# A third take of scores for VectorE in every third head, and a rearranged preparation of keys and queries

## The chip, the cores and the metric

The kernel runs on one core of one Trainium2 chip. The metric is the device time of one execution in microseconds. Engines are called TensorE (PE in the profile, PEld its weight loads), VectorE (DVE), ScalarE (ACT), GpSimd (POOL) and SyncE (SP, which issues most DMAs).

## The reference

A macaron block on x of shape (1, 2048, 128), all in float32:

```python
x = x + 0.5 * ffn(layernorm(x), Wr, Wg, Wu, Wd)      # 9 experts of width 352, top 2, weights renormalised
x = x + attn(layernorm(x), ...)                      # 16 heads of 8, queries and keys = content part + RoPE part
x = x + 0.5 * ffn(layernorm(x), Wr, Wg, Wu, Wd)
...
attn = jnp.einsum('bhqd,bhkd->bhqk', query, key) / scale
attn = jax.nn.softmax(attn, axis=-1)
out = jnp.einsum('bhqk,bhkd->bhqd', attn, value)
return out.reshape(b, s, d_model) @ Wo_w + Wo_b
```

So each of the 16 heads needs 2048 x 2048 exponentials, and the products before and behind them have only 8 columns of content.

## The kernel before

The block runs as one program of five parts: first FFN (0 to 120 us), its combine with the norm and the preparation of keys, queries and values (to 173), the attention loop (to 620), the output projection and the second FFN (to 740), and its combine and the stores.

**Attention loop** (attention_tensor, attention_scalar, attention_vector). The scores of a head are 16 key tiles of 128 rows by 4 chunks of 512 queries, 64 units; a *take* is two units (TAKE = 2), so a head has 32 takes, numbered 0 to 31. Scores live in three pairs of PSUM banks (BUFS = 3): take t uses pair t % 3. TensorE computes take t + 3 at step t, and waits there (taken) until take t has left its banks. Most takes are exponentiated by ScalarE (exps, L1429) into a ring of six takes, EXP. Two takes of each head, 4 and 7 (DVE_TAKES), are VectorE's: it copies the scores to U (copy_scores, L1461) and forms the exponentials with a chain of eight operations (powers, L1471 to L1478) on U, POW and EV, each 2,048 columns wide. TensorE multiplies values by exponentials in groups of four units, one for each query chunk (values, L1384), on four separate sets of 32 columns of the array; ORDER gives after which step each group is issued. The units of VectorE's two takes make up the group OWN at step 26, their counterparts the group REST at step 8. A whole value product of a head accumulates in one bank (V_BANK: bank 6 for heads r = 0 and 2 of three, bank 7 for r = 1). VectorE transposes it (finish, L1486), divides by the sum of the exponentials (divide), copies the values of a later head (head_values), and all its instructions run in the order written in head(): finish of the head before, copy of take 4, divide, head_values, copy of take 7, powers. Three heads (r = 0, 1, 2) make a body; bodies n = 0 to 4, and then head 15 alone.

Each engine executes its instructions in order. A wait is on a semaphore: score counts takes computed, exped and score_copied takes released, pv value groups done, pow_step the steps of the chains, o_copied transposes.

**Preparation** (prepare_tensor, prepare_vector, prepare_scalar, prepare_gpsimd, attention_sync). There are eight units u: four chunks of 512 columns, for keys (u even) and queries (u odd). For each, TensorE makes three products (prepare_product, L1024), VectorE mixes them with the RoPE factors (L1114, L1115, L1117), GpSimd adds the two halves (L1162; for the last unit VectorE does, L1124), ScalarE casts the leading part (L1098) and squares (L1101), GpSimd subtracts to get the rest (L1164; the last on VectorE, L1130), and SyncE writes the two parts to DRAM, from where head by head they are loaded back in the layout of the loop. The parts have two buffers. TensorE adds up squares (norm), VectorE finds the largest (L1134) and raises a flag (safe) on which all engines wait, as with large scores another route would be taken. prepare_values makes the value products of a chunk (L1028), VectorE adds the bias (L1127). The first head's queries are loaded by load_q and two DMAs at L1286 straight from the parts of the last unit.

**Combine** (combine_tensor, combine_vector). When the last scatter of expert outputs has landed (y_done), SyncE loads them back in eight pieces; TensorE multiplies each by a diagonal of weights onto x (L958), VectorE adds the other half (L967). keep_warm and the loop at L953 are products of zeros, whose result nobody reads or which add nothing.

## Time and profile before

| | us |
|---|---|
| median of 3 runs | 762.01 (761.47 to 763.6) |
| the profiled execution, its own time | 764.01 |
| its span | 762.2 |
| mean granted clock of TensorE, share of 2.4 GHz | 0.978 |

The profile covers one execution. "Busy" is the time in which an engine executes; register, branch and semaphore instructions don't count. The timeline merges neighbouring instructions of the same line (x8 is eight of them); the bracket behind a row is the idle time ahead of it, and what ended it. A matmul on float32 data shows as two records, so a group of four value products is x8 and a take x2 (its two products run with float32r data). A granted clock of 1.00 is 2.4 GHz, 0.50 is 1.2 GHz.

### The profile page before, as it was taken

Reading aid. Unit: us, or ns where it says so; the run is one execution under the profiler, and the core shown is the slowest. Engines: PE = TensorE matmul, PEld = TensorE weight load, DVE = VectorE, ACT = ScalarE, POOL = GpSimd, SP = SyncE. Lnnn points to the kernel's source line nnn. Section 1 sums busy time; section 2 is a strip of 40 time slices with the busy share of each in tenths; the row PEclk is TensorE's granted clock in tenths of the full one; section 3 lists DMA queues with packets and bytes.
Section 4 is the critical chain, followed back from the end, with each engine's and each line's share of the span. In section 5 each row is a group of like instructions: output and inputs, shape, how many; then the busy total and the mean of one; then the engine's idle time right before and its main releaser. Section 6 shows DMA issues by size and latency. Waiting matters only on the chain.

```text
span 762.2 us, 15006 instructions
## 1 busy us (share of the span) xinstructions
PE 720.5 (95%) x5070; PEld 356.4 (47%) x5071; DVE 445.4 (58%) x613; ACT 624.5 (82%) x895; POOL 202.7 (27%) x194
## 2 busy tenths in 40 slices
PE   8899997988999999999999999999999998999976
PEld 4599986432222222222222222222222235799965
DVE  5622222866596587678669569669559648422212
ACT  6588850547999999999999999999999976488830
POOL 6477772360000000000000000000000001577770
PEclk9999998997999999999999999999999999999996
DMA  9333313153101001001101100100100001111115
GB/s 298 112 95 117 97 50 129 37 163 109 64 18 43 29 16 43 35 9 42 37 9 39 41 15 29 42 21 21 42 0 0 1 1 56 35 51 50 47 49 172
DMA packets 24949, 43.19 MB, mean 57 GB/s; under 512 B 4474, under 2 KB 16222, under 8 KB 23944
## 3 DMA queue, kind: packets, MB, share of 16 engines
q1 hardware_dynamic: 19144, 31.24, 12.6%
q0 software_dynamic: 4608, 8.93, 3.6%
q10 hardware_dynamic: 1152, 2.46, 0.9%
q8 instruction: 25, 0.41, 0.2%
q14 instruction: 20, 0.16, 0.1%
HBM read 30.74 MB, written 12.32 MB: 56 GB/s over the span
## 4 chain that ended last, share of the span: by engine, by line
PE 66%; ACT 9%; issue 8%; DMA 6%; POOL 5%; DVE 4%; SPq 1%; ACTq 1%; POOLq 0%; DVEq 0%
PE PS L1384 27%; PE PS L1357 19%; PE PS L752 10%; ACT shared L1429 7%; PE PS L761 5%; POOL y_dram L886 2%; DMA y_dram<-shared,idx 2%; DMA shared<-xn_dram,idx 1%; DMA shared<-y_dram 1%; POOL shared L1164 1%; PE PS L537 1%; PE PS L958 1%; PE PS L744 1%; DMA q_dram<-shared 1%; POOL shared L1162 1%
## 5 line engine op out<-in xcount | busy, mean ns | idle before, releaser
L1429 ACT ACTIVATE shared<-PS 128x1024 f32<-128x1024 f32 x480 | 443.5, 1107 | 8.1 <-PE PS L1357 7.0
L1384 PE MATMUL PS<-shared,vslot 128*32 128x512 f32 x1920 | 257.2, 608 | 0.1
L1357 PE MATMUL PS<-qslot,kslot 64*128 64x512 f32 x1024 | 204.6, 463 | 6.8 <-ACT shared L1429 6.7
L1357 PEld LDWEIGHTS PS<-qslot,kslot 64*128 64x128 f32 x1024 | 86.5, 185 | 249.3 <-ACT shared L1429 243.1
L1678 POOL TENSOR_TENSOR X<-X,bo_rows 128x128 f32<-128x128 f32 x16 | 28.7, 1796 | 411.4 <-PE PS L1357 411.4
L1477 DVE SCALAR_TENSOR_TENSOR XNT<-XNT,cosT 128x2048 f32<-128x2048 f32 x48 | 112.2, 2338 | 1.6
L752 PE MATMUL PS<-xgT,wcur 128*128 128x128 f32 x864 | 109.5, 276 | 1.9 <-ACT xgT L803 1.8
L860 DVE TENSOR_TENSOR hidT<-PS,sg 128x384 f32<-128x384 f32 x72 | 40.2, 558 | 115.7 <-PE PS L752 65.8
L752 PEld LDWEIGHTS PS<-xgT,wcur 128*128 128x128 f32 x864 | 101.8, 191 | 2.8 <-issue 2.8
L879 POOL DMA_INDIRECT shared<-xn_dram,idx x72 | 69.8, 969 | 46.1 <-DVE idx L675 24.8
L1486 DVE STREAM_TRANSPOSE sg<-PS 128x512 f32<-128x512 f32 x16 | 11.5, 717 | 116.9 <-PE PS L1384 116.9
L886 POOL DMA_INDIRECT y_dram<-shared,idx x72 | 71.7, 996 | 21.9 <-issue 13.1
L811 ACT COPY wcur<-Wgu 128x704 f32 x72 | 55.8, 778 | 23.0 <-DVE woff L682 13.7
L1384 PEld LDWEIGHTS PS<-shared,vslot 128*32 128x32 f32 x1920 | 38.0, 108 | 70.1 <-issue 68.5
L761 PE MATMUL PS<-Wd,hidT 128*128 (+1 forms) x432 | 60.2, 275 | 0.1
L761 PEld LDWEIGHTS PS<-Wd,hidT 128*128 128x128 f32 (+1 forms) x432 | 53.9, 191 | 0.5 <-issue 0.5
L1461 DVE TENSOR_SCALAR cosT<-PS 128x1024 f32<-128x1024 f32 x32 | 39.2, 1224 | 8.2 <-PE PS L1357 7.7
L596 PE MATMUL PS<-zeros_b 128*128 128x512 bf16 x122 | 35.2, 414 | 4.6 <-DVE tri_p L644 1.3
L817 ACT ACTIVATE sg<-PS 128x384 f32<-128x384 f32 x72 | 35.0, 486 | 4.1 <-PE PS L752 3.6
L1472 DVE SCALAR_TENSOR_TENSOR cosT<-sinT,cosT 128x2048 f32<-128x2048 f32 x16 | 36.7, 2292 | 0.6
L1475 DVE SCALAR_TENSOR_TENSOR XNT<-cosT 128x2048 f32<-128x2048 f32 x16 | 36.7, 2292 | 0.5
L1478 DVE SCALAR_TENSOR_TENSOR XNT<-XNT,sinT 128x2048 f32<-128x2048 f32 x16 | 36.7, 2292 | 0.5
(180 smaller groups left out, 503.7 us busy)
## 6 DMA issues: line engine op xcount, KB each, us to landing
kslot<-k_dram SPq DMA_DIRECT2D x30, 256.0 KB
shared<-y_dram SPq DMA_DIRECT2D x16, 256.0 KB, 5.4
qslot<-q_dram SPq DMA_DIRECT2D x31, 128.0 KB
xn_dram<-XN ACTq DMA_DIRECT2D x4, 512.0 KB, 5.1
k_dram<-shared SPq DMA_DIRECT2D x4, 512.0 KB, 3.0
q_dram<-shared SPq DMA_DIRECT2D x8, 256.0 KB, 2.8
Wgu<-in_L_ffn_Wg SPq DMA_DIRECT2D x1, 1584.0 KB, 10.0
Wgu<-in_L_ffn_Wu SPq DMA_DIRECT2D x1, 1584.0 KB, 13.6
```

The source lines that it names most:

```text
L752: last = nc.tensor.matmul(PS[:, bank, n * P:(n + 1) * P], wcur[:, r % WEIGHTS, half, n * P:(n + 1) * P], xgT[:, r % 2, :], start=True, sto ...
L761: last = nc.tensor.matmul(PS[:, Y_BANK[r % 2], 0:D], hidT[0:w, r % 2, n, :], wd[0:w, bass.ds(off + n * D, D)], start=(n == 0), stop=(n == ...
L811: nc.scalar.copy(wcur[:, j % WEIGHTS, :, 0:F], w[:, bass.ds(off, 2 * F)].rearrange("p (g n) -> p g n", g=2)).then_inc(s.wcur, 1)
L860: nc.vector.tensor_tensor(hidT[:, r % 2, :, :].rearrange("p n t -> p (n t)"), PS[:, UP_BANK[r % 2], 0:HC * P], sg[:, r % 2, :], ALU.mult). ...
L879: nc.gpsimd.indirect_dma_start(xg[:, j % RING, :], None, xn_dram[f], bass.IndirectOffsetOnAxis(idx[:, 0, j:j + 1], 0)).then_inc(s.xg[j % F ...
L886: nc.gpsimd.indirect_dma_start(y_dram[f], bass.IndirectOffsetOnAxis(idx[:, 1, j:j + 1], 0), yt[:, j % RING, :], None, bounds_check=NO_ROW ...
L1357: last = nc.tensor.matmul(PS[:, TAKE * (t % BUFS) + j, :], kslot[rows, r, kt * P:(kt + 1) * P].bitcast(F32R), qslot[rows, r, c_ // RG * CH ...
L1384: last = nc.tensor.matmul(PS[32 * c_:32 * c_ + 32, V_BANK[r], :], weights, powers, start=(at == 0), stop=(at == NT - 1))
L1429: nc.scalar.activation(EXP[:, u:u + TAKE, :], PS[:, b:b + TAKE, :], ACT.Exp, scale=LN2).then_inc(exped, 1)
L1461: nc.vector.tensor_scalar(U[:, k * TAKE * CH:(k + 1) * TAKE * CH], PS[:, b:b + TAKE, :].rearrange("p b n -> p (b n)"), LOWEST, None, ALU.m ...
L1472: step(2, nc.vector.scalar_tensor_tensor(U, POW, -MAGIC, U, ALU.add, ALU.subtract))
L1477: step(8 - k, nc.vector.scalar_tensor_tensor(EV, EV, HORNER[k], U, ALU.add, ALU.mult))
```

## The change

In the loop:

- In head r = 1 of each three, VectorE takes a third take, 24 (the first half of key tile 12). After its chain for takes 4 and 7 has ended, it copies the scores into the first half of POW and runs a second chain of eight operations, 1,024 columns wide, on the halves of POW and EV; before the fourth operation, the first that writes EV, it waits for the value group OWN.
- ScalarE leaves take 24 out there (SCALAR lists what it does); the ring's places stay as they were.
- The value group of tile 12 becomes two: REST3 (chunks 2 and 3, ScalarE's) at the old place, and LATE3 (chunks 0 and 1, VectorE's) at step 5 of the next head, behind that head's group 1.
- In head r = 2, VectorE copies take 4 first, and then finishes head r = 1 (which waits for LATE3), divides, copies values and copies take 7.
- Behind the first three takes, and behind each of the next two, TensorE gets three zero products.

In the preparation: the parts have three buffers; the value products of chunks 2 and 3 go behind the norms of units 6 and 7, to banks 6 and 7, and their additions on VectorE follow there, the last behind the flag; the sum of unit 6 joins that of unit 7 on VectorE; for unit 7 ScalarE squares before it casts; three of the norm's 16 tiles (13 to 15) go from ScalarE to GpSimd. In the combine: 24 more zero products behind y_done, and three behind each of the first six pieces.

```diff
@@ -97,9 +97,27 @@
 REST, OWN = "rest of the two tiles", "VectorE's"
+THIRD_HEAD, KB = 1, 12
+THIRD_TAKE = KB * NC // TAKE
+REST3, LATE3 = "rest of the third take's tile", "third take"
+LATE_TAKE = 5
+
+
 ORDER = [(0, 2), (1, 5), (REST, 8), (4, 9), (5, 11), (6, 14), (7, 15), (8, 17), (9, 19), (10, 21), (11, 23), (12, 25),
          (OWN, 26), (13, 28), (14, 30), (15, 31)]
-GROUPS = [g for g, _ in ORDER]
+
+VALUES = sorted([(r, REST3 if (r, g) == (THIRD_HEAD, KB) else g, r * HEAD_TAKES + at) for r in range(SLOTS) for g, at in ORDER]
+                + [(THIRD_HEAD, LATE3, (THIRD_HEAD + 1) * HEAD_TAKES + LATE_TAKE)], key=lambda v: v[2])
+
+COMPLETE = [max(i for i, v in enumerate(VALUES) if v[0] == r) + 1 for r in range(SLOTS)]
+
+STEPS = 8
+TAKES_OF = [DVE_TAKES + ((THIRD_TAKE,) if r == THIRD_HEAD else ()) for r in range(SLOTS)]
+COPIES = [sum(len(t) for t in TAKES_OF[:r]) for r in range(SLOTS + 1)]
+POWERS = [COPIES[r] // 2 * STEPS + (COPIES[r] % 2) * STEPS for r in range(SLOTS + 1)]
+
+SCALAR = [(r * len(ACT_TAKES) + i, r * HEAD_TAKES + t) for r in range(SLOTS) for i, t in enumerate(ACT_TAKES)
+          if t not in TAKES_OF[r]]
...
+        PART_BUFS = 3
...
-        parts = shared[:, 6 * CH:10 * CH].rearrange("p (b a n) -> p b a n", b=2, a=PARTS)
+        parts = shared[:, 6 * CH:].rearrange("p (b a n) -> p b a n", b=PART_BUFS, a=PARTS)
...
-        vslot = sb("vslot", [P, SLOTS, NT + 2, 32], F32)
+        vslot = sb("vslot", [P, SLOTS, NT + 3, 32], F32)
...
+        POOL_ROWS = (13, 14, 15)
...
+        def add_zeros(count):
+
+            for _ in range(count):
+                nc.tensor.matmul(PS[:, COMBINE_BANK[-1], 0:PT * P], zeros_b[:, 0:P], zeros_b[:, 0:PT * P], start=False, stop=False)
...
-            for _ in range(24):
-                nc.tensor.matmul(PS[:, COMBINE_BANK[-1], 0:PT * P], zeros_b[:, 0:P], zeros_b[:, 0:PT * P], start=False, stop=False)
+            add_zeros(24)
+            pe.wait_ge(s.y_done, 1)
+            add_zeros(24)
...
+                if q < PIECES - 2:
+                    add_zeros(3)
...
+        VALUES_BANK = (2, 2, 6, 7)
...
-                if c_ >= 1:
+                if c_ == 1:
                     pe.wait_ge(v_done, c_)
-                if c_ < NC - 1:
+                if c_ < NC - 2:
                     prepare_values(c_)
...
-            pe.wait_ge(mixed, UNITS - 1)
+            norm(UNITS - 2)
+            pe.wait_ge(mixed, UNITS)
+            prepare_values(NC - 2)
             keep_warm(2, 4)
-            norm(UNITS - 2)
-            keep_warm(4, 4)
             norm(UNITS - 1)
-            keep_warm(2, 4)
+            prepare_values(NC - 1)
             pe.wait_ge(nmax_done, 1)
-            pe.wait_ge(v_done, NC)
+            pe.wait_ge(v_done, NC - 1)
...
+                if u < UNITS - 1:
+                    part(u)
+                    squares(u)
+                else:
+
+                    squares(u)
+                    part(u)
...
+                if u >= POOL_UNITS:
+                    dve.wait_ge(mixed, u + 1)
                     dve.wait_ge(square, u - 1)
                     dve.wait_ge(rest1, u - 1)
-                    nc.vector.tensor_tensor(temp[:, FULL, b, :], temp[:, T1, b, :], temp[:, T2, b, :], ALU.add).then_inc(last_unit, 1)
-                if b == (1 if c_ == NC - 1 else 0):
-                    dve.wait_ge(v_ps, c_ + 1)
-                    nc.vector.tensor_tensor(V[:, 4 * c_:4 * c_ + 4, :], PS[:, 2, :].rearrange("p (i d) -> p i d", d=D),
-                                            bc(bv_rows[:, :].unsqueeze(1), [P, 4, D]), ALU.add).then_inc(v_done, 1)
+                    nc.vector.tensor_tensor(temp[:, FULL, b, :], temp[:, T1, b, :], temp[:, T2, b, :], ALU.add).then_inc(last_units, 1)
+                if b == 0 and c_ < NC - 2:
+                    add_values(dve, c_)
+            add_values(dve, NC - 2)
...
+            add_values(dve, NC - 1)
...
+            pool.wait_ge(aln.rstd, 2)
+            for i in POOL_ROWS:
+                nc.gpsimd.tensor_scalar(XN[:, i, :], X[:, i, :], mv[:, i, 0:1], rstd[:, i:i + 1], ALU.subtract, ALU.mult).then_inc(aln.xn4, 1)
...
+                if u < POOL_UNITS:
+                    pool.wait_ge(mixed, u + 1)
+                    if u >= 2:
+                        pool.wait_ge(square, u - 1)
+                    nc.gpsimd.tensor_tensor(temp[:, FULL, b, :], temp[:, T1, b, :], temp[:, T2, b, :], ALU.add).then_inc(full_q, 1)
...
+            if g == REST3:
+                return [(KB, 2), (KB, 3)]
+            if g == LATE3:
+                return [(KB, 0), (KB, 1)]
...
+                        if isinstance(n, int) and n == 0 and t < ORDER[0][1]:
+                            keep_warm(3, V_BANK[0])
...
+                if group == OWN:
+                    pe.wait_ge(pow_step, n * POWERS[SLOTS] + (POWERS[r] + STEPS))
+                if group == LATE3:
+                    pe.wait_ge(pow_step, n * POWERS[SLOTS] + (POWERS[r] + 2 * STEPS))
...
+                    elif group == LATE3:
+                        weights, powers = vslot[:, r, NT + 2, :], EV[:, c_ * CH:(c_ + 1) * CH]
...
+                at, t = SCALAR[e]
...
+            def powers(n, r, k, U, POW, EV, written=lambda: None):
+
+                first = n * POWERS[SLOTS] + POWERS[r] + (0 if k < 2 else STEPS)
+
+                def step(i, inst):
                     inst.then_inc(pow_step, 1)
-                    dve.wait_ge(pow_step, h * STEPS + k)
-
-                dve.wait_ge(score_copied, h * 2 + 2)
...
+                written()
...
+            def head(n, r, first=False, values=True):
+
+                half = TAKE * CH
+                if not first:
+                    if r != THIRD_HEAD + 1:
+                        finish(*before(n, r))
+
+                    dve.wait_ge(pow_step, n * POWERS[SLOTS] + POWERS[r])
+                copy_scores(n, r, 0, U[:, 0:half])
+                if not first:
+                    if r == THIRD_HEAD + 1:
+
+                        finish(*before(n, r))
+                    divide(*before(n, r))
                     if values:
-                        head_values(h - 1 + SLOTS, (r - 1) % SLOTS)
-                copy_scores(h, r, 1)
-                powers(h)
+                        m, q = before(n, r)
+                        head_values(m + 1, q)
+                copy_scores(n, r, 1, U[:, half:])
+
+                powers(n, r, 1, U, POW, EV)
+                if r == THIRD_HEAD:
+                    dve.wait_ge(pow_step, n * POWERS[SLOTS] + (POWERS[r] + STEPS))
+                    copy_scores(n, r, 2, POW[:, 0:half])
+                    own = [i for i, (q, g, _) in enumerate(VALUES) if (q, g) == (r, OWN)][0]
+                    powers(n, r, 2, POW[:, 0:half], POW[:, half:], EV[:, 0:half],
+                           lambda: dve.wait_ge(pv, n * len(VALUES) + (own + 1)))
```

## Rows read from the trace of the kernel before

**Rows 1.** The page: busy us, share, instructions; and the costliest group (busy, mean ns).
```profile
PE 720.5 (95%) x5070; PEld 356.4 (47%) x5071; DVE 445.4 (58%) x613; ACT 624.5 (82%) x895; POOL 202.7 (27%) x194
...
L1429 ACT ACTIVATE shared<-PS 128x1024 f32<-128x1024 f32 x480 | 443.5, 1107 | 8.1 <-PE PS L1357 7.0
```

**Rows 2.** Stretches: length, busy of PE, PEld, DVE, ACT, POOL, clock, DMA.
```profile
250.00:300.00 50.00, 49.58 (x348) 14.19 (x340) 34.53 (x29) 49.69 (x54) 2.11 (x2) 1.00 0.10 33
...
172.52:175.93 3.41, 2.16 (x12) 0.91 (x10) 0.00 (x0) 2.40 (x3) 0.00 (x0) 1.00 0.81 261
...
175.93:179.34 3.41, 2.99 (x14) 0.80 (x14) 1.23 (x1) 2.39 (x3) 0.00 (x0) 0.50 0.09 28
...
179.34:182.76 3.42, 3.42 (x16) 1.01 (x16) 2.44 (x2) 1.94 (x2) 0.00 (x0) 0.50 0.09 27
```

**Rows 3.** Timeline of a head, VectorE: start us, us, line, operation.
```profile
401.60 0.72 DVE L1486 STREAM_TRANSPOSE sg<-PS 128x512 f32<-128x512 f32 x1 [7.29 <-PE PS L1384]
...
404.31 1.23 DVE L1461 TENSOR_SCALAR cosT<-PS 128x1024 f32<-128x1024 f32 x1
...
405.57 1.23 DVE L1471 TENSOR_SCALAR sinT<-cosT 128x2048 f32<-128x2048 f32 x1
...
406.84 2.29 DVE L1472 SCALAR_TENSOR_TENSOR cosT<-sinT,cosT 128x2048 f32<-128x2048 f32 x1
...
419.87 2.29 DVE L1478 SCALAR_TENSOR_TENSOR XNT<-XNT,sinT 128x2048 f32<-128x2048 f32 x1
```

**Rows 4.** The same head, takes 23 to 29: TensorE, and ScalarE's exponentials.
```profile
418.48 1.06 PE L1384 MATMUL PS<-shared,vslot 128*32 128x512 f32 x8
...
420.30 1.07 PE L1384 MATMUL PS<-shared,vslot 128*32 128x512 f32 x8
...
423.56 1.06 PE L1384 MATMUL PS<-XNT,vslot 128*32 128x512 f32 x8
...
419.56 3.93 ACT L1429 ACTIVATE shared<-PS 128x1024 f32<-128x1024 f32 x4
```

**Rows 5.** Timeline of the start of the next head.
```profile
429.53 0.72 DVE L1486 STREAM_TRANSPOSE sg<-PS 128x512 f32<-128x512 f32 x1 [7.37 <-PE PS L1384]
...
431.39 0.96 PE L1357 MATMUL PS<-qslot,kslot 64*128 64x512 f32 x6
...
431.93 4.75 ACT L1429 ACTIVATE shared<-PS 128x1024 f32<-128x1024 f32 x5 [0.16 <-PE PS L1357]
```

**Rows 6.** Timeline of the preparation, and the GpSimd norm rows (ns min/median/max).
```profile
145.01 1.65 ACT L571 ACTIVATE XN<-X,shift,rstd 128x128 f32<-128x128 f32 x4
...
177.39 1.94 ACT L1429 ACTIVATE shared<-PS 128x1024 f32<-128x1024 f32 x2 [1.01 <-PE PS L1357]
...
147.25 1.28 POOL L1164 TENSOR_TENSOR shared<-shared 128x512 f32<-128x512 f32 x1 [3.90 <-ACT shared L1098]
...
165.06 1.38 DVE L1124 TENSOR_TENSOR shared<-shared 128x512 f32<-128x512 f32 x1
...
168.51 0.69 DVE L1130 TENSOR_TENSOR shared<-shared 128x512 f32<-128x512 f32 x1 [1.47 <-ACT shared L1098]
...
169.12 1.60 SPq L1286 DMA_DIRECT2D qslot<-shared  x2
...
L560 POOL TENSOR_SCALAR XN<-X,mv,rstd x6: 782/783/792, 12.9 to 639.6; 128x128 f32<-128x128 f32 x6
```

**Rows 7.** Timeline of the two combines and of one full-clock product group.
```profile
125.31 2.24 PE L958 MATMUL PS<-shared,XN 128*128 128x128 f32 x8 [3.32 <-DMA shared<-y_dram]
...
138.30 1.05 PE L1028 MATMUL PS<-aw,XNT 128*128 128x128 f32 x8
...
743.68 5.28 PE L954 MATMUL PS<-zeros_b 128*128 128x256 bf16 x24 [5.81 <-DMA y_dram<-shared,idx]
...
753.60 5.49 PE L958 MATMUL PS<-shared,XN 128*128 128x128 f32 x24 [1.08 <-DMA shared<-y_dram]
...
759.22 0.61 DVE L967 SCALAR_TENSOR_TENSOR X<-shared,wts,PS 128x128 f32<-128x128 f32 x2 [0.25 <-PE PS L958]
```

211 lines of the change are left out of this document (111 added, 100 removed).

## The prediction

> **What bounds the kernel now.** I read the page's busy shares first [rows 1]: TensorE 95%, ScalarE 82% of the span, VectorE 58%. The averages hide stages, so next comes the table by stretches: in the attention loop (250 to 300 us, and the same up to 600) ScalarE is busy 49.69 of 50 us, TensorE 49.58, VectorE 34.53 [rows 2]. The costliest ScalarE group is the exponential of a take, 480 of them [rows 1]. A head repeats every 27.9 us (429.53 - 401.60 for the same transpose [rows 3, 5]) and ScalarE takes 30 of its 32 takes, so one costs 0.93 us. TensorE looks full but is ahead: its score products start when ScalarE or VectorE releases a bank, as at 431.39 [rows 5]. The order inside a head then says how much room each engine's hand-over has; for that I read the timeline of one head [rows 3, 4] and of the start of the next [rows 5]. Outside the loop, three stretches matter to this change: the preparation of keys and queries [rows 6], the two combines of the expert outputs [rows 7], and the first takes, where TensorE's clock is at 1.2 GHz [rows 2].
>
> **The third take: what it saves.** ScalarE gives up one exponential in each of five groups of three heads (head r=1, take 24): 5 x 0.93 = 4.6 us, if nothing waits.
>
> **What it costs: first stall.** Score banks hold three takes, and TensorE executes in order: the products of take 27 stand behind the release of take 24, and all later scores and values behind them. VectorE can release take 24 only after its first chain, as the copy goes into POW, which the chain's last step reads. In a head that chain runs from the copy of take 7 (404.31) to 419.87 + 2.29 = 422.16 [rows 3]; nothing in it waits for another engine, so it ends there in the new kernel too. The copy (1.22) then ends at 423.4, the products of take 27 at 423.9, and exponential 27 starts at 424.0. Without the third take, exponentials 24, 25, 26, 27 go at 419.56 + 0.93 each [rows 4], so 27 starts at 422.35. It is 1.65 us late although one exponential is gone. TensorE meanwhile sits idle from the end of the group at 420.30 + 1.0 = 421.30 to 423.45. Behind it stand the rest group of tile 12 (two products where the old one had four; between 0.5 and 1.06 us by the group row [rows 4]; I take 1.0, since the four of a group run side by side on separate columns), VectorE's own group and group 13. Laid out in order, take 0 of the next head is exponentiated at 429.05 instead of 426.97: **+2.1 us**, saving included.
>
> **Second stall.** The third chain is eight steps of 1,024 columns. No row has them on SBUF data: two of a kind that takes 1.23 for 2,048, six of 2.29 [rows 3]. Half of each would be 7.8 us in all; with a fixed part (the 512-column operation takes 0.69 [rows 6], so the slope is about 1.04 ns a column) 0.70 and 1.23, with gaps 9.0 us. I take 9.0. After three steps (426.1) it waits for the own group, which TensorE, being late, ends at 426.65 (before: 423.56 + 1.0 [rows 4]); five steps of 1.25 more end it at 433.0. Only then may VectorE copy take 4 of head r=2: 433.05 to 434.3. Before, that copy ended at 431.39 [rows 5]; moved by the 2.1 it would be 433.5. TensorE starts takes 6, 7, 8 exactly at 431.39 and ScalarE idles 0.16 there [rows 5], so there is no slack to speak of: **+0.8 us**.
>
> **Third stall.** In head r=2 VectorE now finishes head r=1 after this copy, and that waits for the late group, which TensorE issues at step 5: take 8 (434.95), group 1 (to 436.0), late group (to 437.0). Then the transpose, the reciprocal, the division and the value copies, 1.5 us in all (404.31 - 401.60, less the copy of 1.22 that lay between them [rows 3]), and a hand-over: the copy of take 7 runs from 438.7 to 439.9, and exponential 10, whose bank it frees, starts at 440.45. In the old head exponentials 6, 8, 9, 10 go from 431.93 [rows 5] every 0.93, so 10 starts at 434.7. The sum of the three is **+5.75 us in each group of three heads**: 2.1 + 0.8 + 2.85. The rest of head r=2 moves along unchanged: its chain starts 0.55 us before exponential 10 rather than 1.3, which eats 0.8 of a slack of 1.4 (chain end 422.16, own group 423.56). Five groups: 28.8 us. If the small operations and half groups are cheap, 4.3 a group; if the waits add handovers, 6.5.
>
> **The clock.** TensorE will be idle 2.1 and 2.5 us in these stalls, with sparse work around. In 172.52 to 175.93 it was busy 2.16 of 3.41 us, never idle for long, and the granted clock then fell to 1.2 GHz for 6.8 us [rows 2]. In these ScalarE was busy 2.39 and 1.94 us of 3.41 and 3.42: 2.5 idle, 1.0 of it ahead of the exponential at 177.39 [rows 6], which I read as a wait for the writes of the parts that it overwrites (they leave SyncE's queue behind the query loads), so 1.5 us is what a drop costs an otherwise full ScalarE. Two drops in three heads, 3.0, less 0.4 under VectorE's chain: +2.6, or 13 us in all (bounds 0 and 6.4 a group, the latter if each drop lasts 6.8 us and every product doubles). The Trainium skill, "TensorE: Matmul & The Clock Gate", on its second failure mode (psum-queue depth-cycling), says that small idles between groups suffice to make the clock swing. By that rule both stalls lose clock; the row above agrees.
>
> **Preparation.** Three rows of the norm go from ScalarE (four in 1.65 [rows 6]) to GpSimd (0.78 each [rows 6], 2.35 together, from 139.9, so its first sum starts at 142.3 instead of 142.07: covered, as the subtraction behind it waited for ScalarE until 147.25). ScalarE's first cast comes 1.1 us earlier, and with it GpSimd's chain of sums and subtractions. The value products of two chunks (1.05 each) leave TensorE's full stretch; with their adds they stand behind the norms, 0.68 us of VectorE ahead of the last subtraction, the other behind the flag. The sum of unit 6 moves to VectorE, 0.69 alone or 1.38 beside GpSimd [rows 6]. With the third buffer the last cast no longer waits 0.8 us for a write. All this makes the largest norm known some 2 us earlier; but the first query loads are issued one after the other on SyncE's queue, whose last pair was out at 170.72 [rows 6], behind the landing of unit 5, which is only 1.1 earlier. So I count **-1.0 us** (0 to -1.8). The Trainium skill, "SBUF — State Buffer", its rules on the shared port pair, says that a VectorE instruction with two SBUF inputs and a GpSimd one that reads SBUF block each other. The pair 1.38 and 0.69 for the same form agrees; by the rule the moved sum could lose 0.7 us, which the query loads cover.
>
> **Zero products.** In the first combine the clock is 1.2 GHz when the first piece lands at 125.3; eight products then take 2.24 us [rows 7], where the same form takes 1.05 at 2.4 GHz [rows 7]. With 24 more zero products (2.8 us at full clock) up to there, VectorE's third piece comes 0.55 us earlier and its chain with it: **-0.55** (from +1.2, if the clock stays low and the zeros between pieces delay them, to -0.7). In the last combine the first 24 end at 748.96 [rows 7]; the new ones delay the first piece to 752, but at full clock a piece and three zeros take 0.85 instead of 0.92, and the last 0.5: last sum 0.9 earlier than 759.22 [rows 7]: **-0.9** (+1.5 to -1.3). In the first takes nine zero products fill the sparse stretch; the 1.5 us of the drop there would go: **-1.5** (0 to -1.5; the wait for the writes stays). Together with the preparation -3.95 us.
>
> **The sum.** 5 x (5.75 + 2.6) - 3.95 = +37.8 us. The profiled execution took 764.0 us (span 762.2), 2.0 above the median of the runs shown; from that median, 762.0, it gives 799.8, from the profiled one 801.8.
>
> **Rivals.**
> (a) *Stalls without loss of clock*: 762 - 3.95 + 28.75 = 786.8. For it: the idle stretches are short and the groups dense. Against it: [rows 2].
> (b) *The clock stays low longer*: two drops of 6.8 us, 3.2 each: 762 + 5 x (5.75 + 6.4) - 3.95 = 818.8.
> (c) *The copy is in time*, the other side: VectorE idles over 7 us a head, so its load allows the take. It decides at take 24: if the copy ends by 421.3 rather than 423.4, products 27 are ready when ScalarE needs them, and the late chain ends before take 4: 762 - 3.95 - 4.65 = 753.4. It needs VectorE's first chain 2.1 us shorter; its rows repeat to 0.1 us in each head.
> (d) *Nothing waits on VectorE, but TensorE becomes the bound*: the late group adds 1.06 in three heads to an engine that is busy 49.58 of 50; 5.3 us take back the 4.65: 762 - 3.95 + 0.65 = 758.7.
>
> **Chances.** Forecast 0.52, (a) 0.19, (b) 0.16, (c) 0.09, (d) 0.04. The likeliest case's own range is 790 to 809; 8 in 10 need (a) and most of (b): 779 to 816. A measurement can tell 0.3% from no change: faster by more 0.10, within 0.03, slower 0.87.
>
> **What would show it.** In the loop: ScalarE's busy share down from 49.7 to some 45 of 50, its idle before the exponential put down to score products, in two pieces in every third head (some 2 us before take 27, and 1.5 and 2 us before takes 9 and 10 of the next); a copy into POW that starts the moment the first chain ends; a transpose of head r=1 some 4 us after the copy of take 4; granted clock at 1.2 GHz after them. The other two heads of three keep their 27.9 us. I am wrong if VectorE's third copy ends before ScalarE starts take 26, or if the clock stays at 1.00 throughout the loop.

## Result and profile after the change

| | before | after |
|---|---|---|
| median | 761.74 us (4 runs, 760.34 to 763.6) | 800.22 us (4 runs, 799.13 to 803.05) |
| ratio | | 1.0512, 95% [1.0488, 1.0536] |
| profiled execution, its span | 764.0, 762.2 | 799.7, 797.5 |
| mean granted clock | 0.978 | 0.976 |

The kernel is 38.5 us slower; 37.8 were forecast. The page after: busy us, share, instructions; then the costliest groups (busy, mean ns, idle time before and its main releaser):

```profile
PE 737.9 (93%) x5157; PEld 360.3 (45%) x5158; DVE 496.1 (62%) x664; ACT 622.8 (78%) x887; POOL 202.0 (25%) x196
...
PE 57%; DVE 22%; issue 6%; ACT 5%; POOL 4%; DMA 4%; SPq 1%; ACTq 0%; DVEq 0%; POOLq 0%
...
L1514 ACT ACTIVATE shared<-PS 128x1024 f32<-128x1024 f32 x475 | 443.2, 1084 | 49.5 <-PE PS L1434 47.4
...
L1434 PE MATMUL PS<-qslot,kslot 64*128 64x512 f32 x1024 | 208.3, 469 | 32.9 <-DVE cosT L1555 15.5
```

ScalarE has five exponentials fewer and hardly less busy time in them (443.2, before 443.5 [rows 1]): one that comes behind a wait stands alone and takes 1.02 us (rows below), in a row they take 0.93. It waits 49.5 us ahead of them (before 8.1). It waits for scores; TensorE's scores wait for VectorE's copies (L1555). The second line, the chain that ended last by engine, now has 22% of VectorE, where the page before had 4%.

The stretches of the loop (length, busy time by engine, clock, DMA), beside 250 to 300 in [rows 2]:

```profile
200.00:250.00 50.00, 44.47 (x297) 12.51 (x292) 41.97 (x37) 42.23 (x46) 2.41 (x2) 0.97 0.10 37
300.00:350.00 50.00, 44.08 (x274) 11.80 (x266) 43.99 (x33) 39.39 (x43) 3.54 (x2) 0.90 0.06 22
350.00:400.00 50.00, 49.37 (x348) 14.13 (x346) 32.21 (x27) 49.69 (x55) 3.39 (x2) 1.00 0.09 32
400.00:450.00 50.00, 44.38 (x306) 12.39 (x306) 39.60 (x30) 43.43 (x47) 2.45 (x2) 1.00 0.05 17
```

A stretch without a third take (350 to 400) is as before, 49.69 of 50. With one, ScalarE is at 42 to 43, and where the clock was low for longer (0.90 on average), at 39.39. Over 200 to 600 us it is busy 360.51 of 400, which is 45 of 50, as forecast.

Two copies of take 7 with three heads between them (a triple, below) measure the loop: 83.55 us before (84.77 in the first three, which hold the low clock of the start), and 91.44, 94.08, 89.98, 94.16, 90.54 after. The third of these, from 363.77 to 453.75, has no low clock, and shows the stalls alone. Its timeline (start, us, engine, line, operation, in brackets the idle time before and its releaser):

```profile
409.59 1.23 DVE L1555 TENSOR_SCALAR sinT<-PS 128x1024 f32<-128x1024 f32 x1
410.85 0.69 DVE L1566 TENSOR_SCALAR sinT<-sinT 128x1024 f32<-128x1024 f32 x1
410.87 0.73 PE L1434 MATMUL PS<-qslot,kslot 64*128 64x512 f32 x4 [2.20 <-DVE sinT L1555]
411.41 2.86 ACT L1514 ACTIVATE shared<-PS 128x1024 f32<-128x1024 f32 x3 [2.08 <-PE PS L1434]
411.58 1.23 DVE L1567 SCALAR_TENSOR_TENSOR sinT<-sinT 128x1024 f32<-128x1024 f32 x1
...
414.07 1.23 DVE L1570 SCALAR_TENSOR_TENSOR XNT<-sinT 128x1024 f32<-128x1024 f32 x1 [0.54 <-PE PS L1468]
...
420.46 1.23 DVE L1555 TENSOR_SCALAR cosT<-PS 128x1024 f32<-128x1024 f32 x1
...
422.59 1.02 ACT L1514 ACTIVATE shared<-PS 128x1024 f32<-128x1024 f32 x1 [0.37 <-PE PS L1434]
423.28 1.03 PE L1468 MATMUL PS<-XNT,vslot 128*32 128x512 f32 x4
...
424.45 0.72 DVE L1579 STREAM_TRANSPOSE sg<-PS 128x512 f32<-128x512 f32 x1 [2.77 <-PE PS L1468]
424.77 1.02 ACT L1514 ACTIVATE shared<-PS 128x1024 f32<-128x1024 f32 x1 [1.16 <-PE PS L1434]
...
426.14 1.23 DVE L1555 TENSOR_SCALAR cosT<-PS 128x1024 f32<-128x1024 f32 x1
...
427.42 0.73 PE L1434 MATMUL PS<-qslot,kslot 64*128 64x512 f32 x4 [2.68 <-DVE cosT L1555]
428.04 2.85 ACT L1514 ACTIVATE shared<-PS 128x1024 f32<-128x1024 f32 x3 [2.24 <-PE PS L1434]
```

The three stalls stand in it in the order forecast. The copy of take 24 (409.59) lets TensorE go on at 410.87, after 2.20 us of nothing, and ScalarE at 411.41. The copy of take 4 comes with the end of the second chain (420.46). The late group (423.28) takes 1.03 us; the transpose waits for it, and the copy of take 7 (426.14) comes 5.68 us after that of take 4 (5.65 forecast: 438.7 - 433.05). Before, 2.0 us lay between them.

By stage, in profiled executions: to the first combine's norm +0.56; from there to the first exponential -1.49; to the copy of take 7 in head 1 -1.87; loop from there to head 15 +41.98 (431.93 against 389.95); on to the last y_done -2.73; from there to the end -1.15. The sum is +35.3, the difference of the spans. The -2.73, in the output projection and the second FFN, was not in the forecast, and the runs don't show a cause: this stage took 147.96 us in the trace before, whose execution lay 2 us above the median (764.01 against 761.74), and 145.2 to 147.0 in the traces of the other kernels here.

### The profile page after: what moved, and what is told of

It is laid out like the page before. It is cut to its first block, busy times and chain, and to the rows that moved or that the text cites. A ratio compares the mean times of both kernels' runs of the same rounds, so it can differ in the third digit from the quotient of the medians.

```text
span 797.5 us, 15261 instructions
## 1 busy us (share of the span) xinstructions
PE 737.9 (93%) x5157; PEld 360.3 (45%) x5158; DVE 496.1 (62%) x664; ACT 622.8 (78%) x887; POOL 202.0 (25%) x196
## 4 chain that ended last, share of the span: by engine, by line
PE 57%; DVE 22%; issue 6%; ACT 5%; POOL 4%; DMA 4%; SPq 1%; ACTq 0%; DVEq 0%; POOLq 0%
PE PS L1468 21%; PE PS L1434 14%; PE PS L778 11%; DVE XNT L1572 7%; PE PS L787 5%; ACT shared L1514 3%; POOL y_dram L912 2%; DVE cosT L1555 2%; DVE XNT L1570 2%; DVE XNT L1573 2%; DVE cosT L1567 1%; PE PS L619 1%; DMA shared<-y_dram 1%; DMA y_dram<-shared,idx 1%; DMA q_dram<-shared 1%
## 5 line engine op out<-in xcount | busy, mean ns | idle before, releaser
L1514 ACT ACTIVATE shared<-PS 128x1024 f32<-128x1024 f32 x475 | 443.2, 1084 | 49.5 <-PE PS L1434 47.4
L1468 PE MATMUL PS<-shared,vslot 128*32 128x512 f32 x1900 | 262.4, 618 | 0.2
L1434 PE MATMUL PS<-qslot,kslot 64*128 64x512 f32 x1024 | 208.3, 469 | 32.9 <-DVE cosT L1555 15.5
L1785 POOL TENSOR_TENSOR X<-X,bo_rows 128x128 f32<-128x128 f32 x16 | 26.9, 1680 | 455.0 <-PE PS L1434 455.0
L837 ACT COPY wcur<-Wgu 128x704 f32 x72 | 55.9, 778 | 23.6 <-DVE woff L708 13.7
L1555 DVE TENSOR_SCALAR cosT<-PS 128x1024 f32<-128x1024 f32 x32 | 38.9, 1217 | 7.2 <-PE PS L1434 6.3
L1573 DVE SCALAR_TENSOR_TENSOR XNT<-XNT,sinT 128x2048 f32<-128x2048 f32 (+1 forms) x21 | 42.8, 2038 | 0.7
L619 PE MATMUL PS<-zeros_b 128*128 128x512 bf16 x125 | 38.5, 438 | 4.6 <-DVE tri_p L670 1.3
## 6 DMA issues: line engine op xcount, KB each, us to landing
Wgu<-in_L_ffn_Wu SPq DMA_DIRECT2D x1, 1584.0 KB, 13.7
```

The lines of the kernel that those rows point to most:

```text
L837: nc.scalar.copy(wcur[:, j % WEIGHTS, :, 0:F], w[:, bass.ds(off, 2 * F)].rearrange("p (g n) -> p g n", g=2)).then_inc(s.wcur, 1)
L1434: last = nc.tensor.matmul(PS[:, TAKE * (t % BUFS) + j, :], kslot[rows, r, kt * P:(kt + 1) * P].bitcast(F32R), qslot[rows, r, c_ // RG * CH ...
L1468: last = nc.tensor.matmul(PS[32 * c_:32 * c_ + 32, V_BANK[r], :], weights, powers, start=(v == mine[0]), stop=(v == last_of_chunk))
L1514: nc.scalar.activation(EXP[:, u:u + TAKE, :], PS[:, b:b + TAKE, :], ACT.Exp, scale=LN2).then_inc(exped, 1)
L1555: nc.vector.tensor_scalar(to, PS[:, b:b + TAKE, :].rearrange("p b n -> p (b n)"), LOWEST, None, ALU.max).then_inc(score_copied, 1)
L1573: nc.vector.scalar_tensor_tensor(EV, EV, HORNER[0], POW, ALU.add, ALU.mult).then_inc(pow_step, 1)
```

## Experiments

Line numbers in rows of experiments are up to four above those of the changed kernel, as lines were added. "Three heads" are as above. All times are compared with the kernel before on the same chip.

**1. The change without the third take.** THIRD_HEAD = -9, and LATE3 leaves the lists. Everything else stays.

> The changed kernel with the third take given back to ScalarE; all else of the change stays (late values, three buffers, sums and norm rows moved, zero products). My theory: the third take alone makes the kernel slower, and the rest is worth about -4 us against the kernel before (-1.5 preparation, -1.5 to -1.9 first takes, -1.1 last combine, first combine about +0.5), so 757.5 to 758.5 us, the loop at 27.85 us a head and ScalarE busy 49.7 of 50. A rival, that the other parts carry some of the loss (late values, bank 6 and 7 used for them, zero products in TensorE's queue): 762 to 770.

Measured: 759.79 us, ratio 0.9964 [0.9943, 0.9984]; three heads in 83.58 to 83.84. That is between the theory (757.5 to 758.5) and the rival (from 762), and in neither. From this kernel to the changed one it is 40.4 us: the third take alone costs that. The rest gains 2.0 us (761.74 - 759.79), of 3.95 forecast; it is the one version here that is faster than before, by 0.4%. Part of what is missing is in the loop itself: from the copy of take 7 in head 1 to that of head 15 it takes 390.65 us, and 389.95 before. Experiment 2 has 390.64, so this 0.7 is not the zero products; what causes it isn't shown.

**2. Without the zero products too.** The previous kernel, and add_zeros gone: neither the second 24 and the three behind each piece, nor the nine in the first takes.

> The kernel without the third take, and also without the zero products that the change adds (24 and three a piece in the combines, nine in the first takes): what is left is the rearranged preparation. My theory: the first takes lose 1.2 to 1.9 us again, the last combine 1.1, the first nothing or gains 0.5, so 761 to 762.5, some 2 us above the kernel without a third take (759.8) and 1 us or less below the kernel before. A rival, that the zero products are worth nothing, as they only fill waits for DMAs: 759.5 to 760.

Measured: 762.3 us, ratio 0.9996 [0.9979, 1.0013]: no difference from before can be measured. That is in the theory's range. Between the two ratios lie some 2.4 us (with intervals of about 1.5 us on each side), so the zero products carry most of what the first kernel gained, and the rearranged preparation shows nothing in the time, though in the trace it is 1.50 us shorter (33.82 to 32.32 from the last step of the norm's statistics to the first exponential). The last combine goes from 15.12 us after y_done to 14.05 with zeros.

**3. Copies of head r = 2 before the transpose.** The third stall is taken away: copies of takes 4 and 7, then the chain, which waits for the late group before the operation that overwrites EV, and only then the finish of head r = 1, with its division and value copies.

```
                 copy_scores(n, r, 0, U[:, 0:half])
-                finish(*before(n, r))
...
                 copy_scores(n, r, 1, U[:, half:])
+                powers(n, r, 1, U, POW, EV, lambda: dve.wait_ge(pv, n * len(VALUES) + COMPLETE[THIRD_HEAD]))
+                finish(*before(n, r))
```

> In head r=2 VectorE copies takes 4 and 7, runs its chain (whose fourth step waits for the late group, as it overwrites EV) and only then finishes head r=1. My theory: the third stall (copy of take 7 behind the late group and the transpose, 2.85 us a group of three heads by the prediction, 3 to 3.5 by the trace of the changed kernel) is gone, and with it the TensorE idle of 2.5 us and most of the clock lost behind it, 0 to 1.5 a group: 5 x 3 to 4.5 = 15 to 22 us less than the changed kernel, 778 to 785 us. A rival, that VectorE's load itself is the limit and the order does not matter: 795 to 800, as the copy of take 7 would still be late by the length of the chains.

Measured: 786.12 us, ratio 1.0296 [1.0251, 1.0341]; three heads in 88.64 to 88.78. That is 1 us above the theory's 778 to 785 and far from the rival's 795 to 800: the gain is there, but smaller than expected. Copy of take 7 now 1.82 us after that of take 4. The gain of 14 us is what the third stall was worth, with some low clock: here 17.1 us of the loop are at 1.2 GHz (3.4 in each three heads, at the first stall), in the changed kernel 27.3.

**4. The third take at 26.** KB = 13.

> The third take is 26 (half of tile 13) instead of 24; all else as in the changed kernel. My theory: VectorE's chain starts its copy at the same time as before (it ends 20.5 us into the head whichever take comes next), take 26 has its scores by then, and the bank is needed 1.85 us later, so ScalarE's stall before the exponential of take 27 shrinks from 2.1 to about 0.4 us. But the second chain, the copy of take 4 and the late group follow VectorE's time, not ScalarE's, so what is won is lost again before takes 8 to 10 of the next head, except 0.5 to 1 us a group (no wait for VectorE's own group): 793 to 798 us. A rival, that the late release of the bank is the loss: 5 x 1.7 to 2.1 less and one clock drop a group less, 785 to 790.

Measured: 800.09 us, ratio 1.0494 [1.0443, 1.0545]: no gain, outside the theory (793 to 798) and further from the rival (785 to 790). The copy comes when the chain has nearly ended, so the first stall is small (no wait of ScalarE over 0.5 us there), but the second chain ends later against the next head. VectorE and ScalarE of one triple (the first three rows are VectorE's):

```profile
510.70 1.23 DVE L1555 TENSOR_SCALAR cosT<-PS 128x1024 f32<-128x1024 f32 x1
516.04 0.72 DVE L1579 STREAM_TRANSPOSE sg<-PS 128x512 f32<-128x512 f32 x1 [4.11 <-PE PS L1468]
517.73 1.23 DVE L1555 TENSOR_SCALAR cosT<-PS 128x1024 f32<-128x1024 f32 x1
...
512.83 1.02 ACT L1514 ACTIVATE shared<-PS 128x1024 f32<-128x1024 f32 x1 [1.53 <-PE PS L1434]
516.66 1.02 ACT L1514 ACTIVATE shared<-PS 128x1024 f32<-128x1024 f32 x1 [2.80 <-PE PS L1434]
519.63 1.94 ACT L1514 ACTIVATE shared<-PS 128x1024 f32<-128x1024 f32 x2 [1.95 <-PE PS L1434]
```

ScalarE idles 1.53, 2.80 and 1.95 us: what the first stall gives back, the later ones take, and the clock is low for 6.8 us in every three heads but the first (3.4).

**5. A short second chain.** The eight operations over 16 columns instead of 1,024; left out are all but 16 columns of the third take's exponentials.

```
-                    powers(n, r, 2, POW[:, 0:half], POW[:, half:], EV[:, 0:half],
+                    powers(n, r, 2, POW[:, 0:16], POW[:, half:half + 16], EV[:, 0:16],
```

> The second chain runs on 16 of its 1,024 columns, so the exponentials of the third take are left out but for these; copy, waits and groups stay. My theory: the first stall stays (the copy waits for the first chain), the second goes (-0.8 us a group), and of the third only what the chain's end brought forward goes, as the copy of take 7 still waits for the late group at step 5 and the transpose: 5 x 0.8 to 1.5 less, 792 to 797 us. A rival, that the 9 us of added VectorE work are what costs: the loss falls to the first stall, 5 x 2.1, about 768 to 775 us.

Measured: 799.52 us, ratio 1.0495 [1.0444, 1.0545]; the theory had 792 to 797, the rival 768 to 775. Some 7 of the 9 us that VectorE's second chain takes are gone, and nothing is gained. VectorE waits instead:

```profile
410.66 1.94 ACT L1514 ACTIVATE shared<-PS 128x1024 f32<-128x1024 f32 x2 [2.13 <-PE PS L1434]
...
420.14 1.23 DVE L1555 TENSOR_SCALAR cosT<-PS 128x1024 f32<-128x1024 f32 x1 [4.36 <-PE PS L1434]
...
424.39 0.72 DVE L1579 STREAM_TRANSPOSE sg<-PS 128x512 f32<-128x512 f32 x1 [3.02 <-PE PS L1468]
```

But this kernel had 34.1 us of low clock in the loop against 27.3. That hides a gain, so in the next two the clock is held up.

**6. The clock held up.** Nine zero products on the value bank that is being added to, behind step 23 of head r = 1 and step 6 of head r = 2, where the first and the third stall are.

```
+                    if t in (HEAD_TAKES + 23, 2 * HEAD_TAKES + 6):
+                        for _ in range(9):
+                            nc.tensor.matmul(PS[:, V_BANK[t // HEAD_TAKES], :], zeros_b[:, 0:P], zeros_b[:, :], start=False, stop=False)
```

> The changed kernel, plus nine zero products added onto the open value bank of the head at the two places where TensorE stands idle: behind step 23 of head r=1 (ahead of the wait for the copy of take 24) and behind step 6 of head r=2 (ahead of the wait for the copy of take 7). They take 1.9 us of the 2.2 and 2.6 us of idle and end before the wait does. My theory: the stalls stay as they are, the clock stays at 2.4 GHz, and the loop loses what its low stretches cost: the one group of three heads without a low stretch took 89.98 us, the mean of the five 92.04, so about 10 us less than the changed kernel, 788 to 792. A rival, that the low clock falls in times when ScalarE waits anyway and costs nothing: 799 to 803.

Measured: 788.9 us, ratio 1.034 [1.0313, 1.0367]; three heads in 89.15 to 89.84, no low clock in the loop. Stretch of this kernel:

```profile
400.00:450.00 50.00, 48.19 (x322) 14.21 (x320) 38.50 (x36) 43.28 (x48) 2.11 (x1) 1.00 0.08 28
```

TensorE is busy 48.19 of 50 us, now with zeros, and ScalarE still 43.28. The stalls are where they were (43.43 in the same stretch of the changed kernel, which had a full clock there too). In the loop the low clock cost 11.7 us (460.2 against 448.5 for five times three heads), that is 0.43 us for each us at 1.2 GHz.

**7. Clock held up, and the short chain.** Edits 5 and 6 together; all but 16 columns of the third take's exponentials are left out.

> The kernel with the second chain on 16 of 1,024 columns (the other exponentials of the third take are left out), plus the zero products of e5_warm, so that the clock no longer hides what the narrow chain brings. My theory: against e5_warm only the 0.6 us of TensorE idle behind the copy of take 4 and the same again in the chain's end go: 3 to 6 us less than e5_warm, so 783 to 788. A rival, that the length of the chain never reaches the path: equal to e5_warm within 1 us; another, that it carries the loss: 770 or less.

Measured: 785.25 us, ratio 1.0286 [1.0259, 1.0314]; three heads in 89.05 (the middle three), 0.8 less than with the full chain (89.84). So some 7 us less of VectorE's work on the third take bring 0.8: the rest lies beside other work.

**8. Copies ahead.** All three stalls taken away: the third take at 28 (KB = 14); the copies of takes 4 and 7 of head r = 2 inside the second chain; the late group at step 11, the finish of head r = 1 behind the chain of head r = 2, and the group OWN of that head at step 29.

```
-THIRD_HEAD, KB = 1, 12
-LATE_TAKE = 5
+THIRD_HEAD, KB = 1, 14
+LATE_TAKE = 11
...
                            lambda: dve.wait_ge(pv, n * len(VALUES) + (own + 1)),
+                           {5: lambda: copy_scores(n, r + 1, 0, U[:, 0:half]), 6: lambda: copy_scores(n, r + 1, 1, U[:, half:])})
```

> A version that should take all three stalls away: the third take is 28 (its scores are there when the first chain ends, and its bank is needed 3.7 us later than that of take 24); the copies of takes 4 and 7 of the next head, whose target U the second chain does not use, are made in the middle of it, behind its steps 5 and 6; the late group is at step 11; head r=1 is finished behind the chain of head r=2; VectorE's own group of r=2 is at step 29. My theory: no engine waits for VectorE for more than 0.3 us, a group of three heads takes 82.7 to 83.3 us, and the kernel 756 to 759, about 0.5 us a group less than the same kernel without a third take (759.8). A rival, that TensorE, with one group more, becomes the bound or VectorE's own group comes too late: 761 to 768.

Measured: 766.05 us, ratio 1.0041 [1.0025, 1.0057]; three heads in 84.91 to 85.23. The theory (756 to 759) missed, the rival (761 to 768) has it. The dear stalls are gone, and it still loses 1.36 us in three heads to the kernel without a third take (83.70, the mean of five). TensorE, 200 to 600 us, here and then in experiment 1:

```profile
200.00:600.00 400.00, 394.18 (x2708) 113.02 (x2710) 330.49 (x257) 389.49 (x420) 23.66 (x14) 1.00 0.08 27
```

```profile
200.00:600.00 400.00, 395.33 (x2756) 113.34 (x2754) 285.53 (x214) 397.33 (x431) 26.19 (x14) 1.00 0.08 27
```

ScalarE is busy 397.33 of 400 us without the third take and 389.49 with it: it has time left, and can't use it. TensorE's work in three heads rises from 82.7 us (395.33 / 400 x 83.70) to 83.8 (394.18 / 400 x 85.06), and ScalarE's is 82.8 (389.49 / 400 x 85.06): TensorE is now the fullest. TensorE's score products wait for VectorE's copies only 1.6 us in these 400. ScalarE's waits in three heads:

```profile
397.07 1.03 ACT L1515 ACTIVATE shared<-PS 128x1024 f32<-128x1024 f32 x1 [0.27 <-PE PS L1435]
398.50 14.30 ACT L1515 ACTIVATE shared<-PS 128x1024 f32<-128x1024 f32 x15 [0.40 <-PE PS L1435]
413.27 17.52 ACT L1515 ACTIVATE shared<-PS 128x1024 f32<-128x1024 f32 x19 [0.47 <-PE PS L1435]
431.14 1.02 ACT L1515 ACTIVATE shared<-PS 128x1024 f32<-128x1024 f32 x1 [0.35 <-PE PS L1435]
432.49 1.94 ACT L1515 ACTIVATE shared<-PS 128x1024 f32<-128x1024 f32 x2 [0.32 <-PE PS L1435]
```

They stand around the copy of take 28 (395.60), behind the late group (411.77), and behind the group OWN of head r = 2, now at step 29 (428.11). Ahead of each, TensorE is at work without a gap.

**9. The late group made thin.** The kernel of 8 with the late group's products over 16 columns instead of 512; left out are the other columns of the third take's value product.

> The version with VectorE's copies ahead (third take 28, 766.05 us, 85.05 us per three heads against 83.7 without a third take), with one thing changed: the value products of the third take's late group go over 16 of 512 columns each; it leaves out the value of the third take at all other columns. Theory (what is left of the cost is TensorE's extra group, about 1 us of full-length half group in each third head, on the chain of waits): three heads in 84.0 to 84.4 us, the kernel 760 to 763 us, and TensorE's busy time in the loop about 4 to 5 us less. Rival (what is left is waits of ScalarE for single banks, not TensorE's work): three heads stay at 84.9 to 85.1 us, the kernel 765 to 767 us.

Measured: 763.82 us, ratio 1.0013 [0.9995, 1.0031]; three heads in 84.36 to 84.61, a little above the theory's range and clearly below the rival's. The late group, in the kernel of 8 and in this one:

```profile
411.77 1.03 PE L1469 MATMUL PS<-XNT,vslot 128*32 128x512 f32 x4
```

```profile
410.26 0.22 PE L1470 MATMUL PS<-XNT,vslot 128*32 128x16 f32 x4
```

The group is 0.81 us shorter and three heads are 0.58 us shorter. So the added group is not hidden: it takes back 0.58 of the 0.93 that ScalarE gives. The other 0.78 of the 1.36 stays with the group made thin. In the trace the wait of 0.47 behind the late group is gone, and the other four are as in 8 (0.27, 0.40, 0.34, 0.32). The last two are missing where OWN of head r = 2 is still at step 26 (experiment 12, last row), so they may be the price of moving that group rather than of the third take; no run has the moved group without a third take.

**10 and 11. The first stall by itself.** The kernel of 8 with the third take at 24 again (KB = 12); then the same with nine zero products behind step 23 of head r = 1.

> The same version with the third take at 24, where the change has it, and all else as it is: the copies of takes 4 and 7 stay inside the second chain and the late group at step 11, so the second and the third stall are gone and the first stands by itself. Theory (the first stall, the copy of take 24 behind the first chain, is worth 1.3 to 2.1 us in each three heads, and a low clock behind it up to 2.5 us more): three heads in 86.3 to 89.5 us, the kernel 773 to 788 us. Rival (the first stall was made up by slack that the others left): 85 to 85.6 us, the kernel at most 769 us.

> The version with the copies ahead and the third take at 24 (786.01 us, 88.6 us per three heads, each with 3.4 us of 1.2 GHz), with nine zero products on the open value bank behind step 23 of head r=1. Theory (the first stall as predicted is 2.1 us with ScalarE's saving in it, on 83.7 without a third take, and the late group comes on top with about 1; the rest of the 4.9 is the low clock): no low clock in the loop, three heads in 86.6 to 87.2 us, the kernel 775 to 780 us. Rival (the clock costs little, the stall itself is larger than predicted): three heads stay above 88.0 us, the kernel at 783 to 786 us.

Measured: 786.01 us, ratio 1.0296 [1.0258, 1.0334], three heads in 88.53 to 88.80; and 776.59 us, ratio 1.0184 [1.0153, 1.0214], three heads in 86.98 to 87.14. Both are in the theories' ranges. ScalarE's row at the stall, without and with zero products:

```profile
230.36 1.94 ACT L1515 ACTIVATE shared<-PS 128x1024 f32<-128x1024 f32 x2 [2.19 <-PE PS L1435]
```

```profile
401.24 2.86 ACT L1518 ACTIVATE shared<-PS 128x1024 f32<-128x1024 f32 x3 [2.06 <-PE PS L1435]
```

Between 8 and 11 lies the place of one take: 2.0 us in three heads (87.07 against 85.06). Between 11 and 10 lies the clock: 3.4 us at 1.2 GHz in each three heads cost 1.55.

**12. First and second stall, clock held up.** The kernel of 3 with nine zero products behind step 23 of head r = 1.

> The version with the transpose of head r=1 moved behind the second chain of head r=2 (786.12 us, 88.7 us per three heads, each with 3.4 us of 1.2 GHz), with the same nine zero products behind step 23 of head r=1. It has the first and the second stall and not the third. Theory (the second adds 0.8 to the first; the third, by the difference to the 89.8 of the change with zero products, 2.2 to 2.8): no low clock in the loop, three heads in 87.0 to 87.6 us, the kernel 777 to 782 us. Rival (the second stall costs nothing, and the third all of the rest): three heads as in the other kernel of this call, 86.6 to 86.9 us, and the third then over 2.9 us.

Measured: 778.11 us, ratio 1.0208 [1.0176, 1.0241]; three heads in 87.10 to 87.25, which is in the theory's range, but only 0.1 above 11, as the rival had it. The rival's price for the third stall, over 2.9, didn't come. ScalarE's idle times, to be read against those of the changed kernel above:

```profile
401.21 2.86 ACT L1517 ACTIVATE shared<-PS 128x1024 f32<-128x1024 f32 x3 [2.07 <-PE PS L1434]
404.29 7.74 ACT L1517 ACTIVATE shared<-PS 128x1024 f32<-128x1024 f32 x8 [0.22 <-PE PS L1434]
412.41 1.02 ACT L1517 ACTIVATE shared<-PS 128x1024 f32<-128x1024 f32 x1 [0.38 <-PE PS L1434]
414.59 25.80 ACT L1517 ACTIVATE shared<-PS 128x1024 f32<-128x1024 f32 x28 [1.17 <-PE PS L1434]
```

2.07, 0.38 and 1.17 are the same as there (2.08, 0.37, 1.16); the fourth, 2.24, is missing, and three heads are 2.5 us shorter than with it (experiment 6). This is the third stall. The 0.38 and 1.17 are the second; in the kernel of 11 they are gone, but waits of 0.55, 0.35 and 0.33 stand at the late group and behind the moved OWN, and so little lies between 11 and 12.

**The loop in one table**, from the first copy of take 7 to that of head 15, five times three heads:

| kernel | us | low clock in it | step from the row above |
|---|---|---|---|
| 1, no third take | 418.5 | 0 | |
| 8, third take, no stall | 425.3 | 0 | +6.8; 2.9 of it the added group (experiment 9), the rest not separated |
| 11, with the first stall | 435.4 | 0 | +10.0 |
| 12, with first and second | 435.9 | 0 | +0.6 |
| 6, with all three | 448.5 | 0 | +12.5 |
| the change | 460.2 | 27.3 | +11.7, clock |

## Why the forecast came out, point by point

**What the change does to the loop: held.** The third take costs 40.4 us (experiment 1), of 41.75 forecast. In the trace the loss comes in head r = 1 and the next; the order of the three stalls, who waits for whom, and the distances of the copies in the timeline (5.68 against 5.65 us; copy of take 24 to copy of take 4 in the next head 10.87 against 10.9) are as worked out.

**The stalls' sum: right within half a us, with luck in its parts.** Forecast 5.75 in three heads, measured 6.0 (448.5 less 418.5, by five). Its division was less good, and the errors cancel. The first was given +2.1, ScalarE's saving and the half group included; it is 2.0 on top of 1.36 that the third take costs with no stall at all. The second was given +0.8. With the chain cut to 16 columns 0.8 goes, but putting it there in place of copies made ahead adds only 0.1: the two measurements disagree on what it is worth, as the kernel with the copies ahead has waits of its own (1.2 us in three heads, experiment 12), and it stays open. For the same reason the 1.36 may be more than the third take costs by itself. The third was given +2.85 and measures 2.5.

**The clock: two sizes wrong, and by luck they cancel.** The step "two drops in three heads, ... +2.6, or 13 us in all" had the cost near: 11.7. But it took ten drops of 6.8 us at 1.5 less a small cover. There were six in the loop, four of 3.4 us and two of 6.8, 27.3 us together, and one us of low clock costs 0.43 to 0.45 us here (11.7 / 27.3, and 7.7 / 17.1 in experiment 10), where the stretch of [rows 2] gave 0.22. That stretch was limited by a wait for writes as well; that in the dense loop TensorE's slower products stand on the path instead is my reading, and no run separates it. The forecast of "granted clock at 1.2 GHz after them" was met in four of the five triples only. The same stall, the first, followed by 1.2 GHz in the second triple and by the full clock in the third (each pair of rows: the stretch with the stall, and the next):

```profile
313.66:317.07 3.41, 1.23 (x10) 0.32 (x9) 3.25 (x3) 1.58 (x2) 0.00 (x0) 1.00 0.00 0
317.07:320.49 3.42, 3.42 (x14) 0.69 (x16) 2.31 (x3) 2.04 (x3) 0.00 (x0) 0.50 0.00 0
...
408.67:412.08 3.41, 1.21 (x8) 0.44 (x8) 3.22 (x4) 1.33 (x2) 0.00 (x0) 1.00 0.00 0
412.08:415.49 3.41, 3.41 (x26) 0.80 (x22) 2.80 (x4) 3.20 (x5) 0.00 (x0) 1.00 0.00 0
```

The Trainium skill, "TensorE: Matmul & The Clock Gate", second failure mode (psum-queue depth-cycling), was read as: both stalls lose clock. The traces agree in that the clock swings behind TensorE's idles of 2.1 to 2.7 us between groups; but only six of these ten stalls were followed by a low clock, and the idles of up to 0.4 us in experiment 8 left the clock of the loop at 1.00.

**First combine: missed.** The step "VectorE's third piece comes 0.55 us earlier ... -0.55" failed. The clock was at 2.4 GHz from the first piece on (products of a piece in 0.71 us), and the third piece hadn't landed:

```profile
127.35 0.60 DVE L1001 SCALAR_TENSOR_TENSOR X<-shared,wts,PS 128x128 f32<-128x128 f32 x2 [0.27 <-PE PS L990]
129.16 0.71 PE L990 MATMUL PS<-shared,XN 128*128 128x128 f32 x4 [1.61 <-DMA shared<-y_dram]
```

TensorE waits 1.61 us for the transfer, and the norm comes 0.56 later than before. Zero products can't bring data sooner. As far as one trace tells, the delay isn't theirs: without them, in experiment 2, the norm is 0.91 later than before.

**Preparation and first takes.** Forecast -1.0 and -1.5. In the trace -1.49 and -1.87 (experiment 1 has -1.25 and -1.28). Of the second, a part isn't the zero products: without them, in experiment 2, the stage is already 0.96 shorter than before. What bounds them is what was named, the query loads on SyncE's queue (first row) and the wait for writes (second, 0.91 us where [rows 6] have 1.01):

```profile
171.98 0.96 PE L1434 MATMUL PS<-qslot,kslot 64*128 64x512 f32 x6 [2.24 <-DMA qslot<-shared]
...
176.37 3.77 ACT L1514 ACTIVATE shared<-PS 128x1024 f32<-128x1024 f32 x4 [0.91 <-DMA q_dram<-shared]
```

The sums moved to VectorE took 0.69 and, beside GpSimd's subtraction, 0.85 us. The Trainium skill, "SBUF — State Buffer", on the shared port pair, has the second blocked while the first runs. Only 0.3 us of the two ran at the same time here (GpSimd ends at 165.29, the sum begins at 164.99), and it is 0.16 longer; the loss of 0.7 did not come.

**Last combine.** Forecast -0.9, measured -1.15 (14.97 to 13.82): with three zeros behind each piece VectorE's sums follow each other with 0.17 us between them. The other kernels here with these zeros have 13.7 to 14.5, the one without 15.12.

```profile
791.73 0.61 PE L990 MATMUL PS<-shared,XN 128*128 128x128 f32 x4
792.17 0.49 PE L973 MATMUL PS<-zeros_b 128*128 128x256 bf16 x3
792.47 0.61 DVE L1001 SCALAR_TENSOR_TENSOR X<-shared,wts,PS 128x128 f32<-128x128 f32 x2 [0.17 <-PE PS L990]
```

**The sum outside the loop: twice too large.** -3.95 forecast, -2.0 measured (experiment 1), though the traces show more: the four stages add up to -3.95 in that of the change, by chance the forecast to the digit, and the stage that wasn't forecast gives another -2.73. Single executions of one kernel lie up to 5 us apart (757.46 to 762.28 in experiment 1), so that stages of one pair of traces don't settle 2 us; the 12 runs against 17 do. Together: -2.0 instead of -3.95, 40.4 instead of 41.75. That makes +38.5 (the difference of the medians) where +37.8 was forecast: both parts were too large by some 1 to 2 us, with opposite signs, so part of this closeness is luck too.

**The rivals.** (a), stalls without loss of clock, 786.8, is what experiment 6 makes of the kernel: 788.9. (b) priced the low clock at 32 us (5 x 6.4); it cost 11.7. (c) falls with the changed kernel's own trace, where the copy of take 24 ends after 410.8 and TensorE has waited 2.20 us for it; experiments 8 and 9 add that even with no copy late the take doesn't pay. That outcome is nearer to (d), which had 4 in 100, though not for the changed kernel, whose losses are waits for VectorE. For (d) the net price was to be 0.65 us; in the kernel of 8 it is 6.8, of which the added group is 2.9.

## What to carry to other kernels

A free engine's time is worth something only at the place where its result is due: here VectorE idles over 7 us a head, and 7 of the 9 us of its added chain cost 0.8 in three heads. The larger part of the loss came from two copies out of PSUM that VectorE made late, of take 24 behind its first chain (2.0) and of take 7 behind the transpose and the late group (2.5), and from the low clock behind such stalls (2.3). Before moving a tile to the idle engine, write down when it can release the buffer it takes the data from, and what stands behind this release on an in-order engine. Then count what the move adds to the next-fullest engine: here half a group more on TensorE took back 0.58 of the 0.93 us saved, and with all stalls mended the take still lost 1.36 us in three heads.

## What the hardware showed that I had not expected

- **Half a group costs a whole one.** Two products on two sets of 32 columns took 1.03 us (x4 at 423.28), four on four sets 1.06. The Trainium skill, "TensorEngine Tiling (Array Packing)", Key Properties, says that tiles run in parallel and independently; the trace agrees, and so splitting a group in two doubles its time.
- **A stall of 2.2 us can be followed by a low clock that costs 1.55 us more, or by none.** In experiment 10 a low clock came at the same place of every triple, and the five were alike within 0.3 us; in the changed kernel they were 89.98 to 94.16 us, and one had none. What decides between them isn't settled by these runs.
- **Zero products pay where a stall can't be mended.** 18 in each three heads won back 11.7 us of the loop (experiment 6), and 9 won 7.7 (11 against 10).
